# Every fourth node block aggregated from gathered rows (eleven instead of ten), and the diagonal's identity added by VectorE

**Profile.** The page is one execution under the profiler, slowest core; times in us unless marked ns, Lnnn a source line. Parts: engine busy times, 40 slices in busy tenths (PEclk is TensorE's granted clock), DMA queues, the critical chain, the costliest instruction groups (busy, mean ns, idle before and its releaser), DMA issues.

```text
span 1131.8 us, 21409 instructions
## 1 busy us (share of the span) xinstructions
PE 1087.9 (96%) x6770; PEld 928.1 (82%) x6771; DVE 845.2 (75%) x1918; ACT 696.8 (62%) x1807; POOL 590.2 (52%) x569
## 2 busy tenths in 40 slices
PE   7999999999999999999999999989899999999997
PEld 5787887878887788878887788868689999999996
DVE  6898767768785787859786687857467787878785
ACT  5794665757666666666666567655374555646451
POOL 4103675777757676677767776571024343424332
PEclk9999999999999999999999999999999999999999
DMA  8076455655556556565556655462211111111101
GB/s 276 16 289 218 127 152 148 172 156 164 160 151 181 163 153 169 146 180 158 163 145 179 169 158 159 133 170 80 79 63 54 47 42 42 42 46 41 46 24 33
DMA packets 68441, 144.14 MB, mean 127 GB/s; under 512 B 11076, under 2 KB 36558, under 8 KB 68350
## 3 DMA queue, kind: packets, MB, share of 16 engines
q0 software_dynamic: 31808, 102.34, 32.3%
q1 hardware_dynamic: 36542, 40.66, 10.9%
HBM read 117.30 MB, written 25.67 MB: 126 GB/s over the span
## 4 chain that ended last, share of the span: by engine, by line
PE 75%; DVE 8%; ACT 7%; issue 4%; another core or an unknown queue 3%; POOL 1%; DVEq 1%; DMA 1%; ACTq 0%; POOLq 0%; SPq 0%; PEldq 0%
PE bank L1775 35%; PE bank L1752 13%; PE bank L1906 11%; PE bank L1793 7%; PE bank L1893 3%; DVE gl L1337 3%; PE bank L1643 2%; ACT adj L1492 2%; ACT zf L1561 1%; PE bank L1878 1%; ACT hot_row L1509 1%; POOL rstdf L785 1%; ACT hot_row L1516 1%; DMA xs<-in_x 1%
## 5 line engine op out<-in xcount | busy, mean ns | idle before, releaser
L700 POOL DMA_INDIRECT row<-h_table,lists x350 | 400.1, 1143 | 195.2 <-issue 96.1
L1775 PE MATMUL bank<-tab,adj 128*128 128x512 f32 x1911 | 469.9, 395 | 2.9 <-issue 1.4
L1775 PEld LDWEIGHTS bank<-tab,adj 128*128 128x128 f32 x1911 | 359.7, 189 | 84.6 <-issue 3.6
L1492 ACT CAST adj<-bank 128x392 fp32r<-128x392 f32 x608 | 254.5, 498 | 237.6 <-PE bank L1752 176.7
L1112 DVE TENSOR_TENSOR hot_src<-iota_src,turned 128x1536 bf16<-128x1536 bf16 x156 | 149.6, 959 | 144.3 <-PE bank L1752 92.2
L1120 DVE TENSOR_TENSOR hot_key<-iota_key,turned 128x588 bf16<-128x588 bf16 (+1 forms) x468 | 210.6, 503 | 0.0
L1752 PEld LDWEIGHTS bank<-hot_key,hot_src 128*128 128x128 bf16 x1824 | 153.7, 145 | 46.0 <-issue 35.7
L1752 PE MATMUL bank<-hot_key,hot_src 128*128 128x147 bf16 (+1 forms) x1824 | 182.7, 248 | 2.9 <-ACT adj L1492 2.8
L1337 DVE TENSOR_TENSOR gl<-gf,gh 128x384 fp32r<-128x384 f32 (+1 forms) x136 | 118.0, 895 | 30.9 <-ACT gf L1576 30.7
L1574 ACT ACTIVATE gh<-bank,b1e 128x384 fp32r<-128x384 f32 (+1 forms) x136 | 78.3, 576 | 97.1 <-PE bank L1893 97.1
L1793 PE MATMUL bank<-row,hot_row 128*128 128x512 f32 x350 | 115.1, 431 | 9.3 <-ACT hot_row L1516 7.2
(11 more groups left out here) (230 smaller groups left out, 1361.5 us busy)
## 6 DMA issues: line engine op xcount, KB each, us to landing
h_table<-tab SPq DMA_DIRECT2D x5, 2048.0 KB, 8.8
x1f<-x_dram POOLq DMA_DIRECT2D x16, 384.0 KB, 3.8
out<-res SPq DMA_DIRECT2D x48, 128.0 KB
xin<-in_x SPq DMA_DIRECT2D x45, 128.0 KB
x_dram<-x SPq DMA_DIRECT2D x45, 128.0 KB
row<-h_table,lists POOLq DMA_INDIRECT x350
xs<-in_x SPq DMA_DIRECT2D x2, 1536.0 KB, 14.5
h_table<-tab SPq DMA_DIRECT2D x1, 2304.0 KB, 14.2
```

The costliest lines, as they stand in the source:

```text
L700: g.indirect_dma_start(out=row[:, u, :].bitcast(F32), out_offset=None, in_=h_table, in_offset=bass.IndirectOffsetOnAxis(ap=lists[:, m % 2, ...
L1492: s.copy(adj[k][:, :].rearrange("p (q n) -> p q n", n=P)[:, :, at:at + GN], adj_ps[j][:, 0:KEYS].rearrange("p (n q) -> p q n", q=T)).then_ ...
L1775: last = mm(acc[k][:, :], adj[k][:, q * P:(q + 1) * P], tab[:, q, :], start=(at == 0), stop=(at == T - 1), skip_group_check=True)
```

**Timings so far.**

- median of 3 runs: 1132.68 us (1128.27 to 1133.47)
- the profiled execution: 1133.29 us, span 1131.8 us
- TensorE busy: 1087.9 us (96%)
- VectorE / ScalarE / GpSimd busy: 845.2 (75%) / 696.8 (62%) / 590.2 us (52%)
- granted TensorE clock, mean: 0.991
- chain that ended last, by engine: PE 75%, DVE 8%, ACT 7%, issue 4%
- TensorE busy, 200 to 600 us of the span: 98.19, 97.72, 99.41, 98.25 us of each 100

**Task.**

```python
# x: (6250, 256); src, dst: 206250 edges sorted by dst, self loops among them
loop = jnp.arange(N)
src, dst = concat([src, loop]), concat([dst, loop])     # one more self loop
deg  = segment_sum(ones, dst)
norm = rsqrt(deg)[src] * rsqrt(deg)[dst]
h    = layernorm(x) @ W
out  = segment_sum(h[src] * norm[:, None], dst) + b
x    = x + where(out > 0, out, prelu_a * out)
# then x = x + moe_ffn(layernorm(x)), routed on the mean over all nodes (top 2 of 8)
```

**Modification.**

`GFIRST, GCYCLE` picks the gathered blocks. They become 4, 8, ... 44: eleven, with three dense windows for each. 38 blocks are dense. With 36 items (35 chunks and the identity) over three windows of four steps, a dense window has twelve. Where before the cycle of nine blocks gave three windows to one gathered block and four to the next, it is now three throughout. The second part moves the addition of the identity from GpSimd's program to VectorE's, between the third and the fourth of the four one-hot steps.

```diff
-GFIRST, GCYCLE = (5, 9), 9
+GFIRST, GCYCLE = (4,), 4
...
 # GpSimd
-                def add_loop(i):
-                    pool.wait_ge(bank_kept, i * (STEPS * SG) + (STEPS * SG + SG))
-                    own = adj[i % 2][:, DENSE[i] * P:(DENSE[i] + 1) * P]
-                    g.tensor_tensor(own, own.bitcast(F32), ident[:, :], ALU.add).then_inc(loop_added, 1)
...
                     for n in followers(i, STEPS - 1):
                         gather(n)
-                    if i + 1 < ND:
-                        add_loop(i + 1)
                     if i + 4 < ND:
                         load_edges(i + 4)
...
 # VectorE
+                def add_loop(i):
+                    dve.wait_ge(bank_kept, i * (STEPS * SG) + (STEPS * SG + SG))
+                    own = adj[i % 2][:, DENSE[i] * P:(DENSE[i] + 1) * P]
+                    v.tensor_tensor(own, own.bitcast(F32), ident[:, :], ALU.add).then_inc(loop_added, 1)
...
                     own_nodes(b - 1)
                     hot_step(b, k, 2)
+                    add_loop(b - 1)
...
                 x1_stats(T - 2, (T - 2) % 2, 0)
+                add_loop(ND - 1)
```

More of the change, by code:

```diff
@@ L106, in gnn_ffn_kernel @@
     LAST = (ND - 1) % 2
-    assert DENSE[ND - 3:] == [T - 3, T - 2, T - 1] and BY_SP % 2 == 0 and DENSE[FROM + 2] + 1 >= BY_SP <= GATHERED[0] and NGATH % 2 == 0
+    assert DENSE[ND - 3:] == [T - 3, T - 2, T - 1] and BY_SP % 2 == 0 and DENSE[FROM + 2] + 1 >= BY_SP <= GATHERED[0] and NGATH % len(GFIRST) == 0
     def items(i, s):
@@ L732, in _ @@
                 load_edges(3)
-                add_loop(0)
                 for i in range(ND):
@@ L969, in _ @@
             for at, first in enumerate(GFIRST):
-                half = NGATH // 2
+                half = NGATH // len(GFIRST)
                 last = first + (half - 1) * GCYCLE
```

**Effect.** Run time went up by 2.8%.

The changed kernel took 1162.4 us (median of 10 runs, 1155.4 to 1165.6) where the kernel before took 1130.0 us (10 runs, 1123.2 to 1133.5): a ratio of 1.028, 95% interval 1.025 to 1.031. The forecast was 1128 us.

The account below looks back on a forecast made before the run. The prediction took TensorE to bound the stage, unless a feeder falls behind: 1132.7 us for the kernel before, minus 5.6 us of TensorE work, plus 1 us of waiting, gives 1128 us, with a range of 1121 to 1137 us.

Parts of the forecast that it names:

- TensorE's work falls by 5.6 us: On TensorE, turning one dense block (15.3 us) into a gathered one (9.7 us) takes 5.6 us from the path.
- The gather stream fits, at 18.0 of 18.5 us a window, so it costs nothing: On GpSimd, 11.7 gathers and one edge load per window take 18.0 us against TensorE's 18.5 us, so they just fit.
- the forecast's 1.42 us each: GpSimd's price for one gather: 1.15 us plus 0.27 us of issue, together 1.42 us.
- The sum: Whole kernel: 1132.7 us, less 5.6 us of TensorE work, plus 1 us of waiting, gives 1128 us, rounded.
- TensorE's waits for one-hot rows rise by 0 to 3 us: TensorE's waits for one-hot rows of chunks, 6.1 us in six waits, grow by 0 to 3 us, likeliest 1.
- The identity on VectorE costs nothing: On VectorE, the addition takes an estimated 0.4 us per window; the engine is about 73% busy, so it costs nothing.
- taking it off GpSimd helps: On GpSimd, the tight feeder, moving the identity's addition away was expected to help; no separate size given.
- The strongest way to the other side: GpSimd's gathers run 3% slower, TensorE waits about 0.5 us in each of 33 windows: about 1144 us; slower by over 0.5%: 0.15.

**Why the prediction was wrong.**

**The main cause.** With eleven gathered blocks, three dense windows apart (a window is the work of one dense block on TensorE, with 9 or 13 chunks of a gathered block among it), GpSimd issues its indirect DMAs with hardly a pause. While it does, TensorE's completion signals reach ScalarE, VectorE and GpSimd up to 7 us late: of those recorded between 100 and 850 us, 314 of 868 came over 0.5 us late, against 159 of 855 before. ScalarE's copies of the counts and its one-hot rows then come late, TensorE runs dry, and its clock falls. Leaving a quarter of the gathers out of the changed kernel, with the work of the other engines unchanged, took it from 1.028 to 0.968 of the kernel before (1104.3 us against 1140.4), with 73 late signals. Putting arithmetic of about the same length in their place left it at 0.973, with 12. Adding gathers of 32 bytes a partition to the kernel before made that one slower by 3.4%, with 287.

**TensorE's work falls by 5.6 us.** Right, as far as the windows show it. The forecast took it from the distances between TensorE's starts, 15.3 us for a dense block and 0.27 us for a chunk, which gives 17.7 us for a window with 9 chunks and 18.8 us for one with 13. The quickest windows of the changed kernel take 17.90 and 18.86 us.

**The gather stream fits, at 18.0 of 18.5 us a window, so it costs nothing.** This step failed. The stream did keep up: TensorE waited for a gathered row for 1.1 us in all. But the sum asked only whether GpSimd is quick enough, and took a nearly full GpSimd to be harmless for everybody else. It also took the mean of windows that differ: one with 13 chunks asks 14 issues of GpSimd, 19.9 us at the forecast's 1.42 us each, against TensorE's 18.8 us; at their closest they came 1.31 us apart (18.4 us), without a pause. That such a stream isn't harmless stood in the trace of the kernel before. Here are four successive windows of that kernel, with 9, 9, 13 and 13 chunks (start and end in us, length, then busy us and number of instructions for TensorE, its weight loads, VectorE, ScalarE and GpSimd, then granted clock, DMA share, GB/s):

```profile
306.80:324.90 18.10, 18.10 (x110) 14.75 (x109) 13.38 (x32) 10.90 (x30) 11.88 (x12) 1.00 0.55 151
324.90:342.80 17.90, 17.90 (x109) 14.57 (x108) 15.36 (x36) 13.75 (x39) 10.93 (x11) 1.00 0.54 151
342.80:363.50 20.70, 19.44 (x113) 15.45 (x112) 12.94 (x30) 13.78 (x38) 14.96 (x16) 1.00 0.63 178
363.50:384.20 20.70, 19.82 (x114) 15.52 (x114) 11.66 (x27) 11.08 (x29) 13.77 (x15) 1.00 0.64 181
```

In the first two TensorE is never idle; in the last two it is idle for 1.26 and 0.88 us, and the window is 2.8 us longer than the second for four chunks more, which cost 1.1 us (4 x 0.27). The change made 22 windows of the second sort out of ten.

**The sum, with what it lacked.** In the kernel with a quarter of the gathers left out, windows take 19.05 us (13 chunks) and 17.94 us (9 chunks) in the mean. Against these, the kernel before (10 windows at 20.94 us, 15 at 18.24) loses 10 x 1.89 + 15 x 0.30 = 23 us and the changed one (22 at 21.25 us, 11 at 18.66) loses 22 x 2.20 + 11 x 0.72 = 56 us. That is 33 us more, less the 5.6 us of work: 27 us, and the spans differ by 27.8 us. The missing term was 33 us where the forecast had put 1 us of waiting.

The 33 us can also be read from TensorE's own times. Its idle time rose by 23.1 us (43.9 to 67.0), and its busy time by 4.7 us where 5.6 us less was due, which makes 10.3 us. The second part fits the clock: between 100 and 855 us the granted clock stood at its lower level (1.2 GHz of 2.4) for 37.5 us in all, against 17.1 before, and 20.4 us more at half the clock cost 10.2 us, by estimate. The window that holds the seven-microsecond delay shows it (398 to 424 us of the kernel after, mean clock 0.87; columns as above). The clock fell at 406.6 us, and TensorE had been idle since 404.26:

```profile
398.10:424.10 26.00, 22.41 (x114) 17.25 (x114) 13.57 (x33) 12.56 (x35) 17.20 (x17) 0.87 0.59 170
```

**TensorE's waits for one-hot rows rise by 0 to 3 us.** Too small: they rose from 6.1 to 15.2 us between 150 and 720 us, and those for the casts of the counts by 6.3 us (1.6 to 7.9).

**The identity on VectorE costs nothing.** Right: alone it gave a ratio of 0.9995 (0.996 to 1.003). That taking it off GpSimd helps was not borne out: with it back on GpSimd the eleven-block kernel stood at 1.030 (1.023 to 1.038), where the change stood at 1.028.

**The strongest way to the other side** was the gather stream running 3% slower and falling short by 0.5 us in each of 33 windows, with 1144 us. It named the right engine, but its mechanism didn't occur: the rows were there in time, the signals weren't. Its price of 16 us was half of what was missing. Its own sum doesn't give the 0.5 us either: 3% on 18.0 us is 18.5 us, just the length of the window.

**What stays open.** Why TensorE's signals wait can't be seen in these traces. That it is the signals and not the execution of the matmuls can: after the longest delay, the signals of four chunk matmuls were recorded 0.034 us apart, where a chunk takes 0.27 us. The runs don't separate GpSimd's issuing of a gather from the transfers that it starts: they rule out the bytes, but small and halved gathers still fetch as many rows. Nor do they separate the length of an unbroken run of gathers from their number in some ten microseconds: arithmetic and gaps reduce both.

**What to carry to other kernels.**

An engine that is off the critical path and nearly full of DMA issues can go with a slowdown of the others without ever being waited for (TensorE waited 1.1 us for its rows, and the kernel lost 33 us), so a feeder's share of a window is not the only thing to sum. When a change makes one kind of window the rule, price it by the windows of that kind that the kernel already has, one by one, and not by a mean over a stretch. And when several engines wait for "remote" and start again within a microsecond of each other, look at which engine's signal they all lacked, and what ran meanwhile.

**What was not expected of the hardware.**

- During close runs of indirect DMAs on GpSimd, casts that needed TensorE's signals started up to 7.2 us late, where a cast otherwise starts 0.5 us after its first count matmul. The signals then came in a burst, in order, 0.034 to 0.051 us apart, and ScalarE, VectorE and GpSimd went on within 1 us.
- Only TensorE's were held up: between 100 and 850 us, 314 of its 868 recorded signals were over 0.5 us late in the changed kernel, and none of ScalarE's or VectorE's over 0.02 us.
- It doesn't go by bytes: with half of them the DMA share fell from 0.59 to 0.33 and the ratio stayed at 1.028. Gathers of 32 bytes per partition did it as well, and took as long to issue (1105 ns, against 1141 ns at 2 KB).
- It doesn't go by how busy GpSimd is: with 493 us of 700 busy, a quarter of its gathers replaced by multiplications of 128x128, no cast was over 0.35 us late, and 12 signals of 874 over 0.5 us.
- The kernel before, already tuned, carries some 23 us of it, 2% of its time.
